# A graph layer's edge stages: one GpSimd wait for four row fetches, and the selectors of two edge blocks in one VectorE operation

## What was changed

GpSimd waits for gp only at every fourth block, and there for what the last of the four needs. VectorE makes the selectors of both blocks of a pair in one tensor_tensor (128x250) before the first block, in place of one tensor_scalar (128x125) before each.

```diff
                 def fetch_rows(n):
                     b, cn = n % NB, (CA if n < NB else CB)
-                    if n >= SL:
-                        pool.wait_ge(gp, (n - SL) // G + 1)
+                    if n >= SL and n % 4 == 0:
+                        pool.wait_ge(gp, (min(n + 3, 2 * NB - 1) - SL) // G + 1)
                         pool.nop(nofuse=True)
                     if n < NB:
                         fetch_weight(b)
@@ prepare_rows(c, cn)
                         if i == 0 and n >= HS:
                             dve.wait_ge(gm, n - HS + 1)
-                        nc.vector.tensor_scalar(sel[s][:, i, :], iota16[:, 0:NT], table[:, b, 2:3], None, ALU.is_equal)
+                        if i == 0:
+                            nc.vector.tensor_tensor(sel[s][:, :, :], iota16[:, 0:NT].unsqueeze(1).broadcast_to([EB, G, NT]),
+                                                    table[:, b:b + G, 2].unsqueeze(2).broadcast_to([EB, G, NT]), ALU.is_equal)
                         dve.wait_ge(gh, n * G + i + 1)
```

## What the kernel has to compute

```python
seg  = edge_type * n + dst
agg  = segment_sum(x[src], seg, num_segments=N_REL * n)
cnt  = segment_sum(ones, seg, num_segments=N_REL * n)
mean = agg.reshape(N_REL, n, -1) / maximum(cnt, 1.0).reshape(N_REL, n, 1)
h1   = einsum('rni,rio->no', mean, W_rel) + x @ W_root + b_rgcn
```

## Where the time went without the edit

| | |
|---|---|
| time before, median of 3 runs | 4326.41 us (4319.85 to 4335.71) |
| the profiled execution: time / span | 4333.94 us / 4332.2 us |
| TensorE busy | 3648.4 us (84%) |
| VectorE busy | 1982.1 us (46%) |
| ScalarE busy | 1067.5 us (25%) |
| GpSimd busy | 1547.7 us (36%) |
| mean granted clock of TensorE | 0.894 |

### Profiler output for the unedited kernel

One profiled execution on the slowest core, in us unless ns is written; L12 is line 12 of the kernel. 1 busy time (PEld: TensorE's weight loads), 2 busy tenths in 40 slices (PEclk: granted clock), 3 DMA queues, 4 the chain that ended last, 5 costly groups with the idle time before them and its releaser, 6 DMA issues. The chain is left out here.

```text
span 4332.2 us, 53227 instructions
## 1 busy us (share of the span) xinstructions
PE 3648.4 (84%) x19676; PEld 3154.8 (73%) x19676; DVE 1982.1 (46%) x4247; ACT 1067.5 (25%) x1678; POOL 1547.7 (36%) x1437
## 2 busy tenths in 40 slices
PE   5999999999999997999999997566579563989746
PEld 4777777888888886888888887444469463877536
DVE  5500000355555552555555553666643586214353
ACT  1221212111112112333333433333321110123201
POOL 0588881000000004777777775777720000000000
PEclk9999999999999998999999998556579785989867
DMA  3344343322322226555555555333341023011212
GB/s 117 93 108 106 96 108 100 101 84 83 96 85 83 84 83 162 165 169 172 161 171 169 165 168 146 103 109 113 109 86 40 0 97 95 26 52 39 65 41 92
DMA packets 254680, 448.65 MB, mean 104 GB/s; under 512 B 45653, under 2 KB 125588, under 8 KB 254172
## 3 DMA queue, kind: packets, MB, share of 16 engines
q1 hardware_dynamic: 182310, 292.26, 21.2%
q0 software_dynamic: 72112, 153.00, 13.8%
HBM read 285.92 MB, written 158.83 MB: 103 GB/s over the span
## 5 line engine op out<-in xcount | busy, mean ns | idle before, releaser
L144 PE MATMUL psum<-r_wh,ath 128*125 128x512 f32 (+1 forms) x4320 | 1500.0, 347 | 4.2 <-ACT ys L559 4.2
L145 PE MATMUL psum<-r_wl,ath 128*125 128x512 f32 (+1 forms) x4320 | 1478.4, 342 | 0.0
L147 PE MATMUL psum<-r_wh,atl 128*125 128x512 f32 (+1 forms) x4320 | 1474.7, 341 | 0.0
L144 PEld LDWEIGHTS psum<-r_wh,ath 128*125 128x125 f32 x4320 | 822.9, 190 | 107.6 <-issue 2.8
L145 PEld LDWEIGHTS psum<-r_wl,ath 128*125 128x125 f32 x4320 | 821.7, 190 | 101.7
L147 PEld LDWEIGHTS psum<-r_wh,atl 128*125 128x125 f32 x4320 | 820.8, 190 | 102.9
L559 ACT ACTIVATE ys<-psum 125x512 f32<-125x512 f32 x540 | 322.4, 598 | 1760.9 <-PE psum L147 1743.3
L769 DVE SCALAR_TENSOR_TENSOR yl<-yg,edge_weights,yh 128x512 fp32r<-128x512 f32 (+1 forms) x724 | 445.1, 615 | 484.6 <-ACT yh L544 483.3
L625 PE MATMUL psum<-yh,sel 128*125 128x512 f32 (+1 forms) x724 | 319.7, 443 | 312.2 <-DVE yl L769 312.1
L544 ACT ACTIVATE yh<-yg,edge_weights 128x512 fp32r<-128x512 f32 (+1 forms) x724 | 424.6, 611 | 469.7 <-DMA yg<-scratch_ya,table 198.8
L674 POOL DMA_INDIRECT scratch_table<-records x330 | 417.2, 1264 | 243.9 <-DVE records L850 143.7
(11 more groups left out here) (334 smaller groups left out, 3611.7 us busy)
## 6 DMA issues: line engine op xcount, KB each, us to landing
scratch_ya<-ys SPq DMA_DIRECT2D x340, 250.0 KB
r_raw<-in_L_gnn_W_rel SPq DMA_DIRECT2D x34, 1536.0 KB, 8.9
scratch_yb<-ys SPq DMA_DIRECT2D x170, 250.0 KB
r_raw<-in_L_gnn_W_rel SPq DMA_DIRECT2D x34, 768.0 KB, 6.5
edge_weights<-scratch_inv,table POOLq DMA_INDIRECT x362, 3.9
yg<-scratch_ya,table POOLq DMA_INDIRECT x362, 4.5
yg<-scratch_yb,table POOLq DMA_INDIRECT x362, 2.9
scratch_table<-records POOLq DMA_INDIRECT x330, 4.3
```

The source lines that it names most:

```text
L144: nc.tensor.matmul(o, lh, rh, start=start, stop=False)
L145: nc.tensor.matmul(o, lh, rl, start=False, stop=False)
L147: last = nc.tensor.matmul(o, ll, rh, start=False, stop=stop)
```

## Measured

Change in run time: +0.77%.

| | before | after |
|---|---|---|
| time, median of 5 runs | 4328.91 us (4319.85 to 4337.93) | 4363.48 us (4359.22 to 4366.15) |
| span of the profiled execution | 4332.2 us | 4360.9 us |
| mean granted clock of TensorE | 0.894 | 0.892 |

The kernel became slower: the ratio is 1.0077 (95% interval 1.0058 to 1.0096), and the medians lie 34.6 us apart.

A forecast was written before the change was run, and what follows sets the result against it. GpSimd was taken to set the pace of both edge stages. 4326 us plus 25 us of tail stalls plus 3 us for the joined selector made 4354 us, rounded down to 4352 us, with a range of 4322 to 4384 us.

The forecast's parts named there:

- How much depth was taken: At the start of a batch: at most four blocks may be open, where eight were allowed for each before.
- GpSimd bounds both stages: Edge stages: GpSimd's fetches and gaps fill 951 of 950 us in the middle stage, 456 of 470 us in the tail.
- the saved waits and no-ops are worth nothing: Before three fetches in four: the wait and no-op saved look free, since gaps are equal without them; no gain counted.
- the middle stage hardly stalls: Middle stage: the new limit of four open blocks hardly stalls GpSimd, as two were open at 2200 us.
- The stalls' size: Tail: a stall of 1.5 to 2 us in each of some 15 dense groups, about 25 us.
- The rounding down at the end of the sum: Sum of 4354 us: rounded down a little to 4352 us, since not every batch boundary falls into a full ring.
- The selector's part: Joined selector on VectorE: as a two-input operation it may stretch fetches running beside it; 3 us added, a guess.
- The strongest way to the other side: After each dense group the ring drains fast enough that stalls stay under 0.5 us each: not slower, 4332 us.

## Looking back

### Why the prediction was right

The prediction was 4352 us with a range of 4322 to 4384 us and slower as the likeliest outcome; measured were 4363.5 us, 34.6 us above the kernel before. The range was wide enough to hold no change as well, so what speaks for the prediction is that its mechanism was seen and tested, and less that its number fell inside.

**The main cause** is the stricter target of the joined wait, where GpSimd sets the pace. In the tail a row fetch takes 0.95 us or more and has a gap of 0.3 us before it, so 362 of them fill the stage, and each stop of GpSimd moves its end. The wait for four asks for the buffer of the last of them, so at most four blocks are open (fetched, not yet prepared) when a batch begins, where the kernel before allowed six. While TensorE works on a dense group of products (5.2 to 6.7 us, about once in 33 us), the sums stand still and GpSimd runs ahead; at the batch's boundary it stops until the sums have gone on and the next pair is prepared. With the wait for four alone the kernel took 4360.2 us beside 4331.7 us; with the whole change and twelve buffers in the tail, so that eight blocks may be open at a boundary, it took 4331.1 us, and the stops were gone.

**How much depth was taken** was misread: the prediction had the limit go from eight open blocks to four. Buffers come free by pairs, and the wait before a fetch with an even number already asked for all but six: at fetch 564 it asked for 558 prepared blocks, and the new one asks for 560. So all the stops come from a cut of two blocks, from six to four. The 25 us were not worked out from the eight, so the forecast of the time did not hang on it.

**That GpSimd bounds both stages** was right. Before the change, fetches and gaps filled 951 of 950 us in the middle stage and 456 of 470 us in the tail. The proof is that idle time turned into run time: 27.8 us more of it before the tail's fetches, and 3.8 us by which the fetches themselves grew, made the tail's fetches take 31.6 us more, out of 34.6 us of the medians.

**That the saved waits and no-ops are worth nothing** fits all that was measured. It was read from the gap of 305 ns, which was as long before a row fetch with nothing ahead of it as before a weight fetch with a wait and a no-op. A kernel with the strict target and a wait before every block, so 537 waits more than the one with the wait for four alone, took 4359.8 us where that one took 4360.2 us. The Trainium skill's page "DMA: Bandwidth & Descriptors", in "SWDGE vs HWDGE vs iDMA", says that a GpSimd core computes the descriptors of such transfers in software. The trace is in line with it, though it does not show what GpSimd does in that time: before the change a fetch of 512 columns took 942 ns at its shortest and 946 ns in the median, one of 256 columns 940 and 946 ns, and a weight fetch of a single column 938 and 944 ns, so what a fetch costs GpSimd hangs on the fetch and not on the columns of a row. (The means, 1071, 979 and 1035 ns, lie further apart; why was not traced.)

```profile
L704 POOL DMA_INDIRECT yg<-scratch_ya,table x362: 942/946/2390, 1659.1 to 2658.7; - x181
L694 POOL DMA_INDIRECT edge_weights<-scratch_inv,table x362: 938/944/2265, 1657.8 to 2657.4; - x181
```

**That the middle stage hardly stalls** was right. It was read from the count of open blocks, two of them at 2200 us. After its first batch, idle time put down to VectorE there was 5.8 us in 950 us (22.9 us before), and all idle time ahead of its fetches was 212.7 us (213.3 us before), which is the ordinary gap of 0.3 us each time. Only the stop before the first batch grew, from 19.4 to 22.2 us, since it waits for two pairs and no longer for one.

**The stalls' size** was right in sum and off in its parts: 25 us were estimated, as 15 stops of 1.5 to 2 us. The trace shows 12 clear ones that lose 2.2 us each beyond the ordinary gap (26 us), three in the last 25 us of the tail that lose 5.8 us (one of them, of 3.43 us, the longest of all behind the start), and two slight ones (0.6 us). Against these 32.4 us stand 6.7 us of stops that the kernel before had too. The wait at the tail's start, 11.1 us before, grew by 2.1 us besides. In the whole tail, the wait put down to VectorE went from 35.1 to 61.5 us, 26.4 us more. The rounding down at the end of the sum, on the ground that not every boundary meets a full ring, had no support: each of the 14 dense groups from 2744 us on brought a stop. A group lasts as long as four to five fetches with their gaps, so a boundary comes up in it or right behind it. Without it the sum stood at 4354 us; it also started from 4326 us, where the kernel before has a median of 4329 us over five runs and of 4332 us over 19.

**The selector's part** was 3 us, as a guess; alone it took 4.6 us (ratio 1.0010, interval 1.0000 to 1.0019). VectorE did get time back: 421 ns for one operation on 250 elements in place of two of 303 ns on 125. The Trainium skill's page "VectorE: DVE Perf Modes", in "Rules for kernel authors", advises, for chained operations, to minimize their count. The selectors are no chain, but the trace goes the same way: one operation in place of two saved 185 ns of 606. The count is not all that VectorE pays for, as the one on 250 elements took 118 ns more than one on 125. But GpSimd and not VectorE set the tail's pace, so the 185 ns per pair bought nothing that the time shows.

**The rest**: 31.6 us in the tail's fetches leave some 3 us of 34.6 us. These lie within the spread of single runs (18 us before, 7 us after) and are not traced further.

The strongest way to the other side was that the ring would drain fast enough for nearly every batch to find four blocks done (4332 us). It does drain fast after a dense group, but the batch's boundary comes too early for that: the clear stops begin within about 1 us of the group's end, before the sums behind it have freed anything. In one of them the group ended at 2981.83 us, GpSimd stopped at 2982.13 us, and VectorE, which had prepared nothing since 2977.39 us, had the pair that was waited for ready at 2983.77 us.

### What to carry to other kernels

Waiting once for several buffers costs depth: a batch of k in a ring of S can begin with at most S - k blocks open (here eight less four; the kernel before, whose buffers come free by pairs, had eight less two), so count how far the producer runs ahead at the consumer's longest pause, and not on average, before joining waits. Before crediting a joined wait, look at whether the gap ahead of an instruction with a wait is longer than the gap ahead of one without; here both were 0.30 us, and 537 fewer waits gave nothing that the times show. If waits are to be joined all the same, make the ring longer by at least what the batch takes; here halves of buffers that were only half used in the second pass gave the room, four buffers more where two would have restored the old depth (two were not tried).

### What the runs showed that was not expected

The kernels split by their selectors in the mean duration of a row fetch in the tail (2720 to 3190 us): 979 ns before, 976 ns with the wait for four alone and 977 ns with the strict target at each block, against 991 ns in each of the three with the joined selector (alone, in the whole change, and there with twelve buffers). 12 to 15 ns on 362 fetches are 4 to 5 us, about what the joined selectors alone cost. That VectorE's two-input operation holds up GpSimd's fetch is one reading of it; it was not tried apart, and in the middle stage the same split does not show (over the whole stage, the weight and row fetch of a block together took 2091 to 2109 ns with the old selectors and 2109 to 2123 ns with the joined one, so at the edge of what tells them apart).
